# Down projection of the experts as three fp32r products with the weight stationary, weighed one chunk later

### What is the reference?

```
# x: 4096 tokens of D = 128; E = 8 experts, F = 512, capacity 640 tokens per expert and choice
gate = silu(einsum('ecd,efd->ecf', disp, wi_gate))
up   = einsum('ecd,efd->ecf', disp, wi_up)
expert_out = einsum('ecf,edf->ecd', gate * up, wo)          # the down projection
out = out + where(valid, ew * expert_out[eid, pos_c], 0)    # for each of the two choices
```

### What was edited?

The down projection of a chunk keeps the weight stationary and runs three fp32r products (high by high, low by high, high by low) per block f into a transposed result, which ScalarE copies to SBUF and TensorE transposes back, one block f later. h is split by ScalarE (high) and VectorE (low). The weight splits now cover the down weights as well and move from GpSimd to ScalarE (high) and VectorE (low), after the first chunk of an expert. The weighing moves from VectorE to ScalarE, to the end of the next chunk, also across experts. Some buffers of the first half share memory with the low weights.

```diff
-            def split_weights(e, v, loads):              # GpSimd
-                ...
-                nc.gpsimd.tensor_copy(W_HI[v][:], W_RAW[v][:, 0:2 * F]).then_inc(w_hi_ready, 1)
-                pool.wait_ge(w_hi_ready, e + 1)
-                nc.gpsimd.tensor_tensor(W_LO[v][:], W_RAW[v][:, 0:2 * F], W_HI[v][:].bitcast(F32), ALU.subtract
-                                        ).then_inc(w_ready, 1)
...
+            def round_products(it, n, f, nt):            # ScalarE
+                m = 4 * n + f
+                act.wait_ge(h_ready, 24 * it + (m + 1))
+                if f == 0:
+                    wait(act, dn_full, 6 * it + (n - 1))
+                nc.scalar.copy(H_HI[n % 2][:, f, 0:nt * P], H[m % 2][:, 0:nt * P]).then_inc(hh_ready, 1)
+            def keep_products(it, n):
+                nt = CHUNKS[n % 3][1]
+                act.wait_ge(dn_full, 6 * it + (n + 1))
+                wait(act, y_full, 6 * it + n)
+                nc.scalar.copy(YT[:, 0:nt * P], YT_PS[:, 0:nt * P]).then_inc(yt_ready, 1)
+            def weigh(it, n):
+                t0, nt = CHUNKS[n % 3]
+                v = n // 3 % 2
+                act.wait_ge(y_full, 6 * it + (n + 1))
+                wait(act, returned[n % 2], scattered(it, n))
+                for t in range(nt):
+                    k = (t0 + t) * P // CAP
+                    ins = nc.scalar.activation(YS[n % 2][:, t, :], Y_PS[:, t * D:(t + 1) * D], ACT.Copy,
+                                               scale=XL[v][:, t0 + t, D + k:D + k + 1])
+                ins.then_inc(y_ready, 1)
+            def round_weights(it, v):
+                act.wait_ge(raw_in[1 - v], 32 * it + 32 * (v + 1))
+                wait(act, dn_full, 6 * it + 3 * v)
+                nc.scalar.copy(W_HI[1 - v][:], W_RAW[1 - v][:]).then_inc(w_hi_ready, 1)
             def pair(it, last):
                 for v in range(2):
                     for c, (t0, nt) in enumerate(CHUNKS):
+                        n = 3 * v + c
+                        started = not (isinstance(it, int) and it == 0 and n == 0)
                         for f in range(FT):
+                            if f == 2 and started:
+                                keep_products(it, n - 1)
...
                             nc.scalar.activation(SG[m % 2][:, 0:nt * P], GATE_PS[m % 2][:, 0:nt * P], ACT.Silu).then_inc(sg_ready, 1)
+                            if f > 0:
+                                round_products(it, n, f - 1, nt)
+                        round_products(it, n, FT - 1, nt)
+                        if started:
+                            weigh(it, n - 1)
+                        if c == 0 and not (last and v == 1) and not (isinstance(it, int) and it == 0 and v == 0):
+                            round_weights(it, v)
...
-            def down(it, n, v, nt):                      # TensorE
-                pe.wait_ge(h_ready, 24 * it + 4 * (n + 1))
...
-                for t in range(nt):
-                    for f in range(FT):
-                        mm = nc.tensor.matmul(Y_PS[n % 2][:, t * D:(t + 1) * D], H[n % 2][:, f, t * P:(t + 1) * P],
-                                              W_RAW[v][:, 2 * F + f * D:2 * F + (f + 1) * D], start=(f == 0), stop=(f == FT - 1))
+            def down(it, n):
+                v, nt = n // 3 % 2, CHUNKS[n % 3][1]
+                pe.wait_ge(hl_ready, 24 * it + 4 * (n + 1))
+                wait(pe, yt_ready, 6 * it + n)
+                for f in range(FT):
+                    w = slice(2 * F + f * D, 2 * F + (f + 1) * D)
+                    ps, hi, lo = YT_PS[:, 0:nt * P], H_HI[n % 2][:, f, 0:nt * P], H_LO[n % 2][:, f, 0:nt * P]
+                    nc.tensor.matmul(ps, W_HI[v][:, w], hi, start=(f == 0), stop=False)
+                    nc.tensor.matmul(ps, W_LO[v][:, w], hi, start=False, stop=False)
+                    mm = nc.tensor.matmul(ps, W_HI[v][:, w], lo, start=False, stop=(f == FT - 1))
                 mm.then_inc(dn_full, 1)
+            def turn_back(it, n):
+                pe.wait_ge(yt_ready, 6 * it + (n + 1))
+                wait(pe, y_ready, 6 * it + n)
+                for t in range(CHUNKS[n % 3][1]):
+                    mm = nc.tensor.transpose(Y_PS[:, t * D:(t + 1) * D], YT[:, t * P:(t + 1) * P], IDENT)
+                mm.then_inc(y_full, 1)
...
-                            if f == 1 and c > 0:
-                                down(it, n - 1, v, CHUNKS[c - 1][1])
+                            if f == 1 and started:
+                                down(it, n - 1)
+                            if f == 2 and started:
+                                turn_back(it, n - 1)
                     if not (last and v == 1):
-                        turn_slots(6 * it + (3 * v + 3), it + (v + 1), 1 - v, (0, 1))
-                    down(it, 3 * v + 2, v, CHUNKS[2][1])
-                    if not (last and v == 1):
-                        turn_slots(6 * it + (3 * v + 3), it + (v + 1), 1 - v, (2,))
+                        turn_slots(6 * it + (3 * v + 3), it + (v + 1), 1 - v, (0, 1, 2))
+                if last:
+                    down(it, 5)
+                    turn_back(it, 5)
...
+            def rest_of_weights(it, v):                  # VectorE
+                dve.wait_ge(w_hi_ready, 2 * it + (v + 2))
+                nc.vector.tensor_tensor(W_LO[1 - v][:], W_RAW[1 - v][:], W_HI[1 - v][:].bitcast(F32), ALU.subtract).then_inc(w_ready, 1)
...
+                            if f > 0:
+                                rest_of_products(it, n, f - 1, nt)
+                        rest_of_products(it, n, FT - 1, nt)
+                        if c == 0 and not (last and v == 1) and not (isinstance(it, int) and it == 0 and v == 0):
+                            rest_of_weights(it, v)
```

More of the change, by code:

```diff
@@ L45 @@
 CHUNKS = [(0, 4), (4, 3), (7, 3)]
+WCOLS = 2 * F + FT * D
 KBUF = 4
@@ L110, in program @@
         C = sb("C", [P, NCONST])
-        W_RAW = [sb(f"w_raw{v}", [P, 2 * F + FT * D]) for v in range(2)]
-        W_HI = [sb(f"w_hi{v}", [P, 2 * F], F32R) for v in range(2)]
-        W_LO = [sb(f"w_lo{v}", [P, 2 * F], F32R) for v in range(2)]
+        W_RAW = [sb(f"w_raw{v}", [P, WCOLS]) for v in range(2)]
+        W_HI = [sb(f"w_hi{v}", [P, WCOLS], F32R) for v in range(2)]
+        IDX = [sb(f"idx{v}", [P, STILES], I32) for v in range(2)]
+        part0 = ExitStack()
+        CTXM = sb("ctxm", [P, B, LK], F32, part0)
+        CTX_HI = sb("ctx_hi", [P, B * LK], F32R, part0)
+        CTX_LO = sb("ctx_lo", [P, B * LK], F32R, part0)
+        MASKI = sb("maski", [P, B, LK], I32, part0)
+        part0.close()
+        W_LO = [sb(f"w_lo{v}", [P, WCOLS], F32R) for v in range(2)]
         XL = [sb(f"xl{v}", [P, STILES, ROW]) for v in range(2)]
-        IDX = [sb(f"idx{v}", [P, STILES], I32) for v in range(2)]
         part1 = ExitStack()
@@ L124, in program @@
         CTX = s1("ctx", [P, B, LK])
[L125 to L128, removed]
         MASKF = s1("maskf", [P, B, LK])
@@ L192, in program @@
         SG = [s2(f"sg{v}", [P, 512]) for v in range(2)]
-        H = [s2(f"h{v}", [P, FT, 512]) for v in range(2)]
+        H = [s2(f"h{v}", [P, 512]) for v in range(2)]
+        H_HI = [s2(f"h_hi{v}", [P, FT, 512], F32R) for v in range(2)]
+        H_LO = [s2(f"h_lo{v}", [P, FT, 512], F32R) for v in range(2)]
+        YT = s2("yt", [P, 512])
         YS = [s2(f"ys{v}", [P, 4, D]) for v in range(2)]
@@ L201, in program @@
         K_PS = [MX[0], MX[1], QP, DEN_PS]
-        GATE_PS, UP_PS, TB, Y_PS = BANK[0:2], BANK[2:4], BANK[4:6], BANK[6:8]
+        GATE_PS, UP_PS, TB, YT_PS, Y_PS = BANK[0:2], BANK[2:4], BANK[4:6], BANK[6], BANK[7]
         const_in, mask_in, ctx_in, w_in = sem("const_in"), sem("mask_in"), sem("ctx_in"), sem("w_in")
@@ L235, in program @@
         g_full, u_full = sem("g_full"), sem("u_full")
-        sg_ready, h_ready, dn_full, y_ready = sem("sg_ready"), sem("h_ready"), sem("dn_full"), sem("y_ready")
+        sg_ready, h_ready, hh_ready, hl_ready = sem("sg_ready"), sem("h_ready"), sem("hh_ready"), sem("hl_ready")
+        dn_full, yt_ready, y_full, y_ready = sem("dn_full"), sem("yt_ready"), sem("y_full"), sem("y_ready")
         returned = [sem(f"returned{v}") for v in range(2)]
@@ L269, in over_experts, with scattered @@
             pair(E // 2 - 1, True)
+        def scattered(it, n):
+            return 160 * it + 16 * (RETURNS[n][n % 2] if n >= 0 else RETURNS[5][1] - 10)
         RETURNS = [[sum(CHUNKS[m % 3][1] for m in range(n) if m % 2 == w) for w in range(2)] for n in range(7)]
@@ L429, in _ @@
             over_batches(pool, step)
-            def split_weights(e, v, loads):
[L433 to L436, removed]
-                nc.gpsimd.tensor_copy(W_HI[v][:], W_RAW[v][:, 0:2 * F]).then_inc(w_hi_ready, 1)
-                pool.wait_ge(w_hi_ready, e + 1)
-                nc.gpsimd.tensor_tensor(W_LO[v][:], W_RAW[v][:, 0:2 * F], W_HI[v][:].bitcast(F32), ALU.subtract
-                                        ).then_inc(w_ready, 1)
             def pair(it, last):
```

(50 more changed lines are left out.)

### Where does the old version spend its time?

The page is one execution under the profiler, slowest core; times in us unless marked ns, Lnnn a source line. Parts: engine busy times, 40 slices in busy tenths (PEclk is TensorE's granted clock), DMA queues, the critical chain, the costliest instruction groups (busy, mean ns, idle before and its releaser), DMA issues.

```text
span 421.1 us, 7552 instructions
## 1 busy us (share of the span) xinstructions
PE 353.2 (84%) x2592; PEld 295.7 (70%) x2592; DVE 249.7 (59%) x789; ACT 171.6 (41%) x342; POOL 246.8 (59%) x202
## 2 busy tenths in 40 slices
PE   0778899989989998740399999999999999999950
PEld 0466667767666675420389899998989899898950
DVE  4946878898899989764133544344454434445420
ACT  2435647767666675412132323323242332324200
POOL 9514321000774777777004868778686877868484
PEclk9967969999999999865589999999999999999995
DMA  8997011121232231111501634628153462814132
GB/s 257 274 297 270 2 20 29 19 39 33 60 87 64 68 89 57 60 64 51 136 0 15 115 77 40 163 25 177 16 117 74 40 160 25 176 14 37 18 35 25
DMA packets 41921, 34.98 MB, mean 83 GB/s; under 512 B 9104, under 2 KB 38288, under 8 KB 41744
## 3 DMA queue, kind: packets, MB, share of 16 engines
q1 hardware_dynamic: 28320, 24.99, 21.2%
q0 software_dynamic: 13568, 9.58, 16.1%
HBM read 21.64 MB, written 17.73 MB: 93 GB/s over the span
## 4 chain that ended last, share of the span: by engine, by line
PE 62%; DVE 20%; POOL 6%; issue 5%; DMA 3%; ACT 2%; POOLq 0%; DVEq 0%; SPq 0%
PE bank L775 16%; PE bank L586 9%; PE bank L588 9%; PE bank L587 9%; PE bank L663 4%; DVE mneg L871 3%; POOL out L457 3%; POOL slots L408 3%; PE bank L615 2%; PE bank L629 2%; PE bank L642 2%; PE bank L748 2%; DVE rall L1007 2%; PE bank L643 1%; PE bank L653 1%
## 5 line engine op out<-in xcount | busy, mean ns | idle before, releaser
L457 POOL DMA_INDIRECT out<-ys,idx x80 | 124.7, 1559 | 70.1 <-DVE ys L1081 44.7
L1098 DVE TENSOR_TENSOR h<-sg,bank 128x384 f32<-128x384 f32 (+1 forms) x96 | 57.3, 596 | 86.5 <-PE bank L588 60.2
L575 ACT ACTIVATE sg<-bank 128x384 f32<-128x384 f32 (+1 forms) x96 | 50.6, 527 | 109.7 <-PE bank L588 109.7
L775 PE MATMUL bank<-w_raw,h 128*128 128x128 f32 x640 | 76.1, 276 | 1.9 <-DVE h L1098 0.9
L775 PEld LDWEIGHTS bank<-w_raw,h 128*128 128x128 f32 x640 | 74.3, 192 | 3.9 <-DVE h L1098 3.9
L408 POOL DMA_INDIRECT slots<-rall,slot x64 | 62.3, 974 | 18.4 <-issue 18.4
L586 PE MATMUL bank<-ex_hi,w_hi 128*128 128x384 f32 (+1 forms) x192 | 71.5, 372 | 0.0
L587 PE MATMUL bank<-ex_hi,w_lo 128*128 128x384 f32 (+1 forms) x192 | 69.3, 361 | 0.0
L588 PE MATMUL bank<-ex_lo,w_hi 128*128 128x384 f32 (+1 forms) x192 | 69.0, 360 | 0.0
L871 DVE TENSOR_REDUCE mneg<-bank 128x8 f32<-128x512 f32 x64 | 43.0, 685 | 2.9 <-PE bank L615 2.9
L403 POOL TENSOR_TENSOR rstd<-ve,half 128x2 f32<-128x2 f32 x16 | 11.4, 712 | 53.0 <-DVE ve L990 52.6
(11 more groups left out here) (120 smaller groups left out, 540.6 us busy)
## 6 DMA issues: line engine op xcount, KB each, us to landing
slots<-in_empty SPq DMA_DIRECT2D x8, 660.0 KB, 10.0
xl<-slots SPq DMA_DIRECT2D x8, 660.0 KB, 6.9
w_raw<-in_wgu SPq DMA_DIRECT2D x8, 512.0 KB, 3.5
X<-in_x SPq DMA_DIRECT2D x4, 512.0 KB, 7.8
w_raw<-in_wdn SPq DMA_DIRECT2D x8, 256.0 KB, 3.8
out<-X SPq DMA_DIRECT2D x16, 128.0 KB
out<-ys,idx POOLq DMA_INDIRECT x80, 3.3
ks<-kc SPq DMA_DIRECT2D x72, 16.0 KB
```

The costliest lines, as they stand in the source:

```text
L457: nc.gpsimd.indirect_dma_start(out=out[:, :], out_offset=bass.IndirectOffsetOnAxis(ap=IDX[v][:, j:j + 1], axis=0), in_=YS[n % 2][:, t, :], ...
L575: nc.scalar.activation(SG[m % 2][:, 0:nt * P], GATE_PS[m % 2][:, 0:nt * P], ACT.Silu).then_inc(sg_ready, 1)
L775: mm = nc.tensor.matmul(Y_PS[n % 2][:, t * D:(t + 1) * D], H[n % 2][:, f, t * P:(t + 1) * P], W_RAW[v][:, 2 * F + f * D:2 * F + (f + 1) * ...
L1098: nc.vector.tensor_tensor(H[n % 2][:, f, 0:nt * P], SG[m % 2][:, 0:nt * P], UP_PS[m % 2][:, 0:nt * P], ALU.mult).then_inc(h_ready, 1)
```

### How long did it take before?

| | us |
|---|---|
| median of 3 runs | 421.85 (421.6 to 423.48) |
| the profiled execution's own time | 422.91 |
| its span in the profile | 421.1 |
| TensorE busy in the span | 353.2 (84%) |
| VectorE busy | 249.7 (59%) |
| ScalarE busy | 171.6 (41%) |
| GpSimd busy | 246.8 (59%) |
| 300 to 325 us of the span: TensorE, VectorE, ScalarE, GpSimd busy | 24.86, 11.40, 8.05, 19.42 of 25 |

### Did it help?

New time over old: 1.150, so slower.

The changed kernel takes 485.9 us (484.9 to 487.01, 10 runs) against 422.13 us, a ratio of 1.150 with an interval of 1.147 to 1.153. It is 64 us slower; 26 us had been forecast.

A forecast was written before the change was run, and what follows sets the result against it. The prediction took TensorE, its matmuls back to back, to bound the expert stage. From 421.9 us it took 9 saved on TensorE, added 33 idle at six boundaries and 2.5 for the tail: 448 us, range 438 to 459.

The forecast's parts named there:

- the sign: Whole kernel: slower by over 0.5%, chance 0.92; within 0.5%, 0.03; faster by over 0.5%, 0.05.
- The refill wait: Expert boundaries, experts 2 to 7: ScalarE waits for the weight refill before silu, TensorE idles 5 to 6 us, 33 us in all.
- the clock: TensorE after each idle stretch: the granted clock may fall, named as an upward risk with no time given.
- the boundary wait: Slot transposes at the end of an expert: the prediction claimed no wait there and gave it no time.
- The saving on TensorE: Expert stage: the new down projection and transposes save some 1.1 us per expert, 9 us in all.
- the arithmetic on matmuls and transposes: Per expert on TensorE: 8.8 us of down passes go; 7.0 us of fp32r matmuls and 1.1 us of transposes come.
- The tail: End of the kernel: the last scatters on GpSimd get their data later, adding 2 to 3 us.

### Why the prediction had the sign right and the size wrong

**The main cause.** The change costs 64 us because TensorE, which bounded the expert stage without a gap, gets two holes (stretches of idle time) per expert, about 4 us and 2.5 us long, and runs at half clock for some microseconds behind them. With the refill of the weight buffers released earlier alone, which closes the larger hole, the kernel took 444.0 us instead of 485.9; with the slot transposes moved into the last chunk alone, which closes the smaller, 461.4; with both, 423.5, against 422.1 before the change. The profile with both holes open is 62.2 us longer than the one with both closed (482.1 us against 419.9). Of this, 42.0 us are idle time in the holes (24.7 + 17.3), and the other 20 are what is left for the slow stretches.

**The refill wait: right in mechanism, with the clock behind it at nothing.** The prediction had ScalarE weigh the last chunk, thereby start the refill, and then wait for it before any silu, with TensorE idle for 5 to 6 us at six boundaries, 33 us. Order, places and passes were as it said. The trace has 4.61 us of waiting on ScalarE, 1.47 and 1.76 us of passes, and 3.48 + 0.54 = 4.0 us of idle TensorE, 24.7 us at the six, less than forecast. Yet releasing the refill early gave back 42 us. The rest is the clock, here and, in most experts, behind the other hole too. In one expert TensorE came out of the hole at a granted clock of 0.50, that is 1.2 GHz in place of 2.4, for 5.3 us, in which it lost about half of 4.74 busy us, 2.4 us. The prediction named this only as a remark ("may fall") and put no time to it. With matmuls added whose result nobody reads, which kept TensorE busy through both waits, the clock stayed at 1.00 and the time fell by 13.6 us, though ScalarE waited for the refill as long as before. The Trainium skill describes a loop of this kind in "TensorE: Matmul & The Clock Gate", section "Loop structure matters more than you think": a loop that waits for a DMA before its matmuls runs them cold. This trace agrees: 3.48 us idle, then 0.50.

**The step that failed: the boundary wait was not in the sum.** The prediction looked at the down product only as work to be replaced, at 0.11 us a pass. It did not ask what the last one of an expert had been covering. The kernel before ran it between the second and third set of slot transposes, while ScalarE and VectorE split the first. The change moves it into the next expert and puts the three sets side by side, with two banks for them: 2.5 us of idle TensorE at each of seven boundaries, 17.3 us, and while the other hole is also there, another 3.6 us at a clock of 0.53 behind it. Moving the transposes took this wait away and the time down by 24.5 us. Both the order of these calls and the two banks stood in the code and the diff. So two terms stood at nothing in the sum: this wait, 17.3 us, and the clock, about 20 us.

**The saving on TensorE: real, but spent.** The prediction had 1.1 us per expert, 9 us in all. With both holes closed an expert took 24.28 us against 24.49, a saving of only 0.2. With the weight passes cut to two columns as well it took 23.45, a saving of 1.04, and the kernel 417.7 us. So the arithmetic on matmuls and transposes was right; what it left out is that the weight passes, taken off GpSimd, where TensorE never waited for them, now stand in front of silu and h, and delay TensorE by 0.8 us per expert even when their data is there.

**The tail: about as forecast.** The forecast was 2 to 3 us, from later scatters. From the first gate product of the last expert to the end of the span are 38.6 us before the change (382.46 to 421.1) and 43.8 us after it (438.32 to 482.1), 5.1 more. Of this, about 1.3 is the clock behind the last boundary, for with both holes closed these are 42.5 us. By an estimate, another 2.4 is a down product that used to lie in the expert before and now lies in the last one (twelve products 0.17 us apart and three transposes of 0.11), and the saving of 1.1 goes the other way. That leaves about 2.6 us. The last ten scatters take GpSimd the same time in both and end the span; they begin later because each chunk is weighed after the next one.

**The sum by the trace.** The expert of 34.8 us is 24.3 with both holes closed + 4.0 + 2.5 idle + about 2.4 + 1.7 lost to the clock = 34.9 (1.7 is 3.6 us at 0.53). It is the longest; on average an expert takes 34.0 us, which leaves 3.2 for the clock. The forecast of 448 us put right in each term comes out near the measurement: 8 us less idle time at the refill (24.7 in place of 33), 17 more for the boundary waits, about 20 for the clock and 6 for the weight passes (the 5.9 us that cutting them gave) make about 483 us, against 485.9 measured. The term for the clock is a remainder between two profiles, and not measured by itself; the kernel with TensorE kept busy showed 13.6 us of it.

### What carries over to other kernels?

When an instruction block is moved, price not only the block but the wait that it had been covering: look in the code for what stands before and behind it, and for how many buffers the neighbours share. A buffer's release should be tied to its last reader, not to a signal that used to come after it; here the reader had changed from TensorE to the splits, and one wait on another semaphore was worth 42 us ("DMA: Bandwidth & Descriptors" of the Trainium skill, section "Rules for kernel authors": issue the DMA early, wait on its semaphore late; with the refill issued an expert ahead, ScalarE's wait of 4.6 us was gone). And where TensorE has had the full clock for a whole stage, ask of every new hole for two prices, the idle time and the slow stretch that may follow it: here about 20 us on top of 42.

### What did the runs show of the hardware?

- The same wait can cost more or less, by what else is near. The hole of 2.5 us at the boundary was followed by 3.6 us at a clock of 0.53 while the hole of 4.0 us was also in the kernel. With only the boundary holes left, the same 17.3 us in the same seven places, the clock read 1.00 in six of eight stretches of 25 us (0.95 and 0.93 in the others), and most experts took 27.0 us, 2.7 above 24.3. In the kernel with both holes, too, the clock stayed at 1.00 behind the first boundary, at 233.85 us, which no hole at a refill had preceded.
- The two losses seem to overlap somewhat: closing the larger hole alone gave 41.9 us, the smaller alone 24.5, and both 62.4, less than the sum of 66.4. The difference is no larger than the scatter of these runs (2 to 5 us), but the experts agree with it: they got shorter by, on average, 6.8, 3.6 and 9.7 us each.
- Cycles at half clock are partly free when the engines that feed TensorE are late as well: keeping the clock up gave 13.6 us, less than the 20 that the slow stretches had left, and TensorE's waits for h and for the copy of the down result grew by 3.1 us. The rest of the difference stays open.
